# Four of seven key shifts by transfers, and value products shifted after the weighing instead of before

### What does this kernel compute?

```python
offsets = [0, 1, 2, 4, ..., 2048]
pos = arange(s)[:, None] - offsets[None, :]
kg, vg = kh[:, :, clip(pos, 0)], vh[:, :, clip(pos, 0)]
sc = einsum('bhsd,bhskd->bhsk', qh, kg) / sqrt(d)
sc = where(pos >= 0, sc, -inf)
w = softmax(sc, axis=-1)
tele = einsum('bhsk,bhskd->bhsd', w, vg)
```

### What does the change do?

Keys: for the shifts by 2, 4, 16 and 64 partitions (offsets 64, 128, 512 and 2048) a transfer from the ACT queue copies the head's keys from SBUF to SBUF into `j_kf`, one head ahead; PE still shifts the keys for offsets 32, 256 and 1024. Values: instead of shifting V and then weighing it, the far weights of all seven offsets are shifted up by PE (`move_weights`, into the far part of `j_sc`), DVE multiplies V's own rows by them, and PE shifts each product down and adds it to the others in two PSUM slots (`sums`). DVE then copies that sum to `j_pr`, and POOL adds it with the six near products, in six additions a head instead of twelve. The normalised near weights lie in SBUF (`j_near`) instead of in PSUM. The wrapped columns of V come from one matmul of their own. The orders of the offsets change.

```diff
-    ORDER = [32, 0, 64, 1, 128, 2, 256, 4, 512, 8, 1024, 16, 2048]
+    ORDER = [0, 64, 128, 32, 512, 1, 256, 2, 2048, 4, 1024, 8, 16]
+    ORDER_V = [0, 1, 32, 64, 128, 256, 16, 512, 1024, 2048, 2, 4, 8]
     STEPS = 2 * NO
     NEAR = OFFSETS.index(NJ)
     HALF = NJ // 2
+    BY_DMA = [64, 128, 512, 2048]
+    BY_PE = [o for o in OFFSETS if o >= NJ and o not in BY_DMA]
+    NK = 2 * len(BY_PE)
+    NF = NO - NEAR
...
+    sums_step = [STEPS * (f // NF) + NO + ORDER_V.index(NJ << (f % NF)) for f in range(NF * NH)]
+    wrap_step = [STEPS * h + NO - 1 for h in range(NH)]
...
+        KF = [k.sb(f"j_kf{i}", [P, NJ, DH]) for i in range(len(BY_DMA))]
         mx = k.sb("j_mx", [P, NJ])
-        far = k.sb("j_far", [P, NO - NEAR, NJ])
+        near, far = k.sb("j_near", [P, NEAR, NJ]), k.sb("j_far", [P, NF, NJ])
...
+        EVERY = NF + NEAR + 1
+        LAST_FAR = ORDER_V.index(8)
+
+        def place(pos):
+
+            return LAST_FAR if pos == NO else pos + (pos >= LAST_FAR)
...
                 def move(n):
 
-                    u, hf = n // 2, n % 2
-                    h, src, i = u // 14, (K, V)[u // 7 % 2], u % 7
-                    if n >= NSLOT:
+                    h, o, hf = n // NK, BY_PE[n % NK // 2], n % 2
+                    by = o // NJ
+                    if n % NK >= NSLOT:
                         pe.wait_ge(taken, n - NSLOT + 1)
-                        before = n - NSLOT
-                        if before % 14 == 1:
-
-                            pe.wait_ge(wrapped, before // 14 + 1)
-                    pe.matmul(slot[n % NSLOT][:], SH[:, SHIFTS[0] - (1 << i):SHIFTS[0] - (1 << i) + P], src[:, h, columns(hf), :],
+                        if n % NK == NSLOT + 1:
+
+                            pe.wait_ge(wrapped, h + 1)
+                    elif h:
+                        pe.wait_ge(far_taken, h)
+                        pe.wait_ge(taken, NK * h)
+                    pe.matmul(slot[n % NSLOT][:], SH[:, SHIFTS[0] - by:SHIFTS[0] - by + P], K[:, h, columns(hf), :],
                               start=True, stop=True).then_inc(moved, 1)
+
+                def wrap_values(h):
+
+                    pe.wait_ge(taken, NK * h + NK)
+                    pe.matmul(slot[2][:], SH[:, SHIFTS[0] - 1:SHIFTS[0] - 1 + P], V[:, h, columns(1), :],
+                              start=True, stop=True).then_inc(v_wrap, 1)
+
+                def move_weights(h):
+                    pe.wait_ge(far_ready, h + 1)
+                    pe.wait_ge(table, 2)
+                    for i in range(NF):
+                        last = pe.matmul(SC[:, NEAR + i, :], SU[:, 1 << i:(1 << i) + P], far[:, i, :], start=True, stop=True)
+                    last.then_inc(weights_moved, 1)
+
+                def sums(f):
+                    h, i = f // NF, f % NF
+                    by = 1 << i
+                    pe.wait_ge(spread, f + 1)
+                    if i == 0:
+                        pe.wait_ge(taken, NK * h + NK)
+                    for hf in range(2):
+                        last = pe.matmul(slot[hf][:], SH[:, SHIFTS[0] - by:SHIFTS[0] - by + P],
+                                         PR[(EVERY * h + place(ORDER_V.index(NJ << i))) % NPR][:, columns(hf), :],
+                                         start=(i == 0), stop=(i == NF - 1))
+                    last.then_inc(summed, 1)
...
-                    while n < HALVES and half_step(n - NSLOT) < t:
+                    while n < HALVES and half_step(n) - (2 if n % NK else 1) < t:
                         move(n)
                         n += 1
+                    for f in due_in(sums_step, t - 1):
+                        sums(f)
+                    if t in wrap_step:
+                        wrap_values(wrap_step.index(t))
                     for g in due(gate_step, t - 1):
                         outputs(g)
                     for g in due(hidden_step, t):
                         hidden(g)
                     for g in due(turn_step, t):
                         transposes(g)
+                    if t % STEPS == NO and t < STEPS * NH:
+                        move_weights(t // STEPS)
...
+                def fetch_keys(h):
+                    for i, o in enumerate(BY_DMA):
+                        act.dma_start(KF[i][o // NJ:P, :, :], K[0:P - o // NJ, h, :, :]).then_inc(kf_in[i], 16)
+
                 def exponentials(h):
                     act.wait_ge(shifted, h + 1)
                     act.activation(SC[:], SC[:], ACT.Exp, scale=SCALE).then_inc(exped, 1)
-
-                def keep_wrap(h, which):
-
-                    n = 28 * h + 14 * which + 1
+                    if h + 1 < NH:
+                        fetch_keys(h + 1)
...
+                def keep_value_wrap(h):
+                    act.wait_ge(v_wrap, h + 1)
+                    if h:
+
+                        act.wait_ge(weighed, EVERY * h)
+                    act.copy(lead[1][:, 0:HALF, :], slot[2][:]).then_inc(v_wrapped, 1)
+                    act.copy(lead[1][:, HALF:HALF + NJ, :], V[:, h, :, :]).then_inc(v_wrapped, 1)
...
-                    for i in range(1, NO):
-                        n = NO * h + i
-                        pool.wait_ge(weighed, n + 1)
-                        if h or i > 1:
-
-                            pool.wait_ge(folded, (NO - 1) * h + i - 1)
-                        first = PR[(n - 1) % NPR] if i == 1 else acc
-                        dst = K[:, h, :, :] if i == NO - 1 else acc[:]
-                        pool.tensor_tensor(dst, first[:], PR[n % NPR][:], ALU.add).then_inc(folded, 1)
+                    own = [pos for pos in range(NO) if ORDER_V[pos] < NJ]
+                    own = own[:-1] + [NO] + own[-1:]
+                    for m in range(1, NEAR + 1):
+                        pool.wait_ge(weighed, EVERY * h + place(own[m]) + 1)
+                        if h or m > 1:
+
+                            pool.wait_ge(folded, NEAR * h + m - 1)
+                        first = PR[(EVERY * h + place(own[0])) % NPR] if m == 1 else acc
+                        dst = K[:, h, :, :] if m == NEAR else acc[:]
+                        pool.tensor_tensor(dst, first[:], PR[(EVERY * h + place(own[m])) % NPR][:], ALU.add).then_inc(folded, 1)
...
+                def release(i):
+
+                    if i < 0:
+                        return
+                    h, e = i // EVERY, i % EVERY
+                    pos = NO if e == LAST_FAR else e - (e > LAST_FAR)
+                    if pos < NO and ORDER_V[pos] >= NJ:
+                        ve.wait_ge(summed, NF * h + OFFSETS.index(ORDER_V[pos]) - NEAR + 1)
+                    else:
+                        own = [q for q in range(NO) if ORDER_V[q] < NJ]
+                        m = (own[:-1] + [NO] + own[-1:]).index(pos)
+                        ve.wait_ge(folded, NEAR * h + max(1, m))
+
+                for kf in KF:
+                    last = ve.memset(kf[0:SHIFTS[0], :, :], 0.0)
+                last.then_inc(blank, 1)
...
-                        if o >= NJ:
+                        if o in BY_DMA:
+                            i = BY_DMA.index(o)
+                            ve.wait_ge(kf_in[i], 16 * h + 16)
+                            link(ve.tensor_tensor(prod[:], q, KF[i][:], ALU.mult))
+                        elif o >= NJ:
                             for hf in range(2):
-                                n = 28 * h + pos + hf
+                                n = NK * h + 2 * BY_PE.index(o) + hf
                                 ve.wait_ge(moved, n + 1)
                                 ve.tensor_tensor(prod[:, columns(hf), :], q[:, columns(hf), :], slot[n % NSLOT][:],
                                                  ALU.mult).then_inc(taken, 1)
-                            ve.wait_ge(taken, 28 * h + pos + 2)
+                            ve.wait_ge(taken, n + 1)
...
-                    link(ve.tensor_tensor(SC[:, 0:NEAR, :], SC[:, 0:NEAR, :], every(NEAR), ALU.mult))
-                    link(ve.tensor_tensor(far[:], SC[:, NEAR:NO, :], every(NO - NEAR), ALU.mult))
-                    for pos, o in enumerate(ORDER):
-                        i = NO * h + pos
-                        if i >= NPR:
-
-                            old = i - NPR
-                            ve.wait_ge(folded, (NO - 1) * (old // NO) + max(1, old % NO))
-                        w = far[:, OFFSETS.index(o) - NEAR, :] if o >= NJ else SC[:, OFFSETS.index(o), :]
-                        w = w.unsqueeze(2).to_broadcast([P, NJ, DH])
+                    link(ve.tensor_tensor(far[:], SC[:, NEAR:NO, :], every(NF), ALU.mult))
+                    link(ve.tensor_tensor(near[:], SC[:, 0:NEAR, :], every(NEAR), ALU.mult))
+                    ve.sem_inc(far_ready, 1)
+                    for e in range(EVERY):
+                        i = EVERY * h + e
+                        release(i - NPR)
                         dst = PR[i % NPR]
+                        if e == LAST_FAR:
+                            ve.wait_ge(summed, NF * h + NF)
```

(72 more changed lines are left out.)

### What did one profiled run look like?

The page is one execution under the profiler, slowest core; times in us unless marked ns, Lnnn a source line. Parts: engine busy times, 40 slices in busy tenths (PEclk is TensorE's granted clock), DMA queues, the critical chain, the costliest instruction groups (busy, mean ns, idle before and its releaser), DMA issues. The chain is left out here.

```text
span 1426.6 us, 22549 instructions
## 1 busy us (share of the span) xinstructions
PE 1052.3 (74%) x7056; PEld 768.2 (54%) x7056; DVE 1127.4 (79%) x1966; ACT 509.6 (36%) x1023; POOL 591.4 (41%) x444
## 2 busy tenths in 40 slices
PE   5546554564405998999578989989889998477776
PEld 4445543443302446777246666767666776365554
DVE  7879996954597777999698787979797989377776
ACT  4366666200044463333112323333423333133332
POOL 0200000008900157774454535261707081877775
PEclk9878887557757999999889999999999999789998
DMA  8245554998234014553247676867676777277665
GB/s 281 67 177 201 214 198 127 291 333 312 83 119 162 16 59 145 178 180 126 103 133 231 185 234 199 241 191 235 206 220 192 238 215 226 90 212 219 213 207 158
DMA packets 244963, 264.66 MB, mean 186 GB/s; under 512 B 22016, under 2 KB 229248, under 8 KB 242816
## 3 DMA queue, kind: packets, MB, share of 16 engines
q1 hardware_dynamic: 195808, 191.27, 43.1%
q10 hardware_dynamic: 36768, 38.54, 8.1%
q0 software_dynamic: 12288, 33.57, 7.4%
HBM read 166.57 MB, written 96.73 MB: 185 GB/s over the span
## 5 line engine op out<-in xcount | busy, mean ns | idle before, releaser
L1727 POOL TENSOR_TENSOR j_acc<-j_acc,j_pr 128x1024 f32<-128x1024 f32 x80 | 191.2, 2391 | 13.2 <-DVEq L1796 1.4
L1607 PEld LDWEIGHTS j_hp<-j_xT,j_wa 128*128 128x128 f32 x1280 | 157.1, 194 | 9.6 <-issue 5.8
L1607 PE MATMUL j_hp<-j_xT,j_wa 128*128 128x128 f32 x1280 | 157.8, 277 | 0.7 <-issue 0.6
L1880 POOL DMA_INDIRECT m_gt<-slots_out,GIDX x128 | 137.4, 1073 | 41.3 <-issue 38.7
L1107 POOL DMA_INDIRECT slots_in<-g_xr,SIDX x108 | 119.1, 1103 | 65.0 <-issue 64.3
L1727 POOL TENSOR_TENSOR j_acc<-j_pr 128x1024 f32<-128x1024 f32 x8 | 18.8, 2350 | 272.1 <-DVEq L1796 272.1
L1632 PE MATMUL j_slot<-K,SH 128*128 128x512 f32 x224 | 116.1, 636 | 20.6 <-DVE j_prod L1757 11.8
L1765 DVE TENSOR_REDUCE j_sc<-j_prod 128x32 f32<-128x1024 f32 x104 | 127.7, 1228 | 3.6
L1632 PE MATMUL j_slot<-V,SH 128*128 128x512 f32 x224 | 113.7, 627 | 19.1 <-DVE j_pr L1788 14.9
L559 PE MATMUL c_vtp<-ident,c_v 128*128 128x128 f32 x256 | 44.4, 346 | 86.2 <-DVE c_v L486 86.2
L1681 ACT COPY j_ob<-j_op 128x512 f32<-128x512 f32 x80 | 47.0, 587 | 165.5 <-PE j_op L1619 165.5
(11 more groups left out here) (301 smaller groups left out, 2428.0 us busy)
## 6 DMA issues: line engine op xcount, KB each, us to landing
j_wa<-in_L_ffn_W_dram SPq DMA_DIRECT2D x320, 128.0 KB
slots_in<-zero SPq DMA_DIRECT2D x20, 1024.0 KB, 5.9
j_xs<-slots_in SPq DMA_DIRECT2D x80, 256.0 KB, 3.3
j_wb<-in_L_ffn_W_dram SPq DMA_DIRECT2D x160, 128.0 KB, 2.7
slots_out<-j_ob ACTq DMA_DIRECT2D x80, 256.0 KB, 3.1
v_powers<-c_v SPq DMA_DIRECT2D x16, 1024.0 KB, 4.0
e_table<-padded_taps SPq DMA_DIRECT2D x32, 512.0 KB, 7.3
e_table<-v_powers SPq DMA_DIRECT2D x32, 512.0 KB, 6.4
```

What stands on the lines that cost most here:

```text
L1607: last = pe.matmul(hp[b][:, i, own], WA[b][:, t, i, d, :], xT[b][:, d, own], start=(d == 0), stop=(d == KD - 1))
L1727: pool.tensor_tensor(dst, first[:], PR[n % NPR][:], ALU.add).then_inc(folded, 1)
L1880: pool.indirect_dma_start(gt[b][:, n, :], None, o_dram, bass.IndirectOffsetOnAxis(GIDX[:, j, n:n + 1], 0)).then_inc(got[b], 16)
```

### What were the times without the change?

| what | value |
|---|---|
| time, median of 3 runs | 1430.76 us (1425.28 to 1431.29) |
| the profiled execution's own time | 1428.41 us |
| its span | 1426.6 us |
| PE busy | 1052.3 us (74%) |
| DVE busy | 1127.4 us (79%) |
| POOL busy | 591.4 us (41%) |
| ACT busy | 509.6 us (36%) |
| mean granted TensorE clock | 0.876 |
| first key product (line 1757) to start of the last addition (line 1727) | 693.1 to 1235.6 us |

### Faster or slower?

Change in run time: +6.5%.

| | before | after |
|---|---|---|
| time, median | 1431.03 us | 1522.38 us (1521.19 to 1523.79) |
| ratio of after to before | | 1.0646, 95% interval 1.0615 to 1.0678 |
| span of the profiled execution | 1426.6 us | 1521.4 us |
| PE busy | 1052.3 us | 1049.4 us |
| DVE busy | 1127.4 us | 1164.1 us |

The change costs 91 us. PE is no less busy, although 64 half shifts went.

A forecast was written before the change was run, and what follows sets the result against it. It took PE and DVE, both nearly full and waiting on each other for slots, as the bound. Slot waits down 33 us, minus 14 contention, minus 6 new waits, plus 3 shorter tail: about 16 us less, 1415 us, between 1390 and 1441.

The forecast's parts named there:

- PE is left with 58 us less: Experts and attention stage, 540 us: 78 us of key half shifts leave PE, some 20 us of wraps and weight shifts come in.
- Of the slot waits of 41 us, 33 come back: DVE's waits for PSUM slots before key and value products, some 41 us over eight heads, fall by 33.
- 6 us to new waits: Experts and attention stage: waits on moved weights and the far sum were to cost about 6 us.
- DVE's work stays: Per head, single far products save DVE 1.5 us and two copies of the far sum give back about 1.2.
- 14 us of contention with POOL: Two to three more DVE products a head, both operands in SBUF beside GpSimd's additions, take longer: about 14 us in all.
- The strongest way to be slower: Near value and first key products, ten a head, pay 0.7 us each, 56 us against 33 back: about 1452 us; slower 0.22.

### Why was the prediction wrong?

**The main cause.** The time rose by 91 us, from 1431.0 to 1522.4, because the value phase of each of the eight heads (from the softmax to the last weighted product) went from 23.4 to 33.8 us, 83 us in all. In that phase PE has no slack, and had none before: from the first expert matmul that a gate of the phase feeds to the end of the phase it was busy 19.7 of 20.0 us a head before the change and 27.4 of 28.2 us after it (means of heads 1 to 6). It shifts there, and it does the expert matmuls whose gates DVE awaits. V's shifts needed nothing of the softmax: of the 28 matmul records of a head's fourteen half shifts (a half shift moves 16 of the 32 columns), six were made before the softmax ended and ten before that first expert matmul. The summing matmuls that replace them need DVE's weighted products, so all 28 come after it and push the expert matmuls, and with them the gates, back.

Three comparisons show that it is the value part and PE. With the transfers taken off ACT and the near weights put back into PSUM, 31.4 of the 33.8 us stay. Between the kernel with the key part alone (POOL issuing) and that one, the value part alone takes the time from 1455.8 to 1491.7 us and the phase from 25.4 to 31.4 us. With five of seven sums then cut short, and everything else kept, the phase falls to 25.8 us and the kernel from 1491.7 to 1460.4 us: PE's summing work is what that phase waits for. So of the 10.4 us a head, 6.0 come with the value part alone; and of the 91 us, 36 come with it, 31 with ACT's issue of the transfers and the near weights in SBUF together, and 22 with the key part that is left.

How the growth divides is read from the traces and was not isolated by a run. With the transfers off ACT and the near weights in PSUM the stretch above takes 27.4 us instead of 20.0. It has 28 records of shifting instead of 20 (at 0.47 us a record, from four in 1.88 us, an estimate of 4 us), 92 of the experts instead of 82, and a granted clock of 0.90 instead of 0.99. The seven weight moves of a head lie ahead of it: with them left out the phase fell by 0.5 us only, and the time stayed within the intervals (1489.0 and 1491.7 us).

Point by point:

- *PE is left with 58 us less.* This is the step that failed. It counted PE's work over the whole stage and took the value shifts as unchanged, because their number stays; what changed is when they can start, and that was in the phase that PE paces. PE's busy time went from 1052.3 to 1049.4 us. The shifts, wraps and weight moves do fall, from 229.8 to 184.3 us (records of the stage), by 45.5 and not 58 us, but the same expert matmuls rose from 246.3 to 277.8 us, since PE now stands between bursts (87.6 us for gates, 9.4 before) and runs slower behind a pause (mean granted clock 0.839, 0.876 before). And what fell was key shifts: the key phase, from there to the next head's softmax, did not shorten from it (39.6 before, 40.9 after; 37.8 and 38.5 in the two kernels with the key part alone), since DVE sets its pace, busy 35.6 of 39.7 us before and 36.8 of 41.0 after (heads 1 to 6).
- *Of the slot waits of 41 us, 33 come back.* In the stage DVE's waits for slots, 49.1 us and not 41, fell to 18.5, by 30.6, about as forecast. But they were no gain: in their place DVE waited 51.6 us for the Silu ahead of the gate (4.1 before), 26.0 for V's copy and 9.8 for the far sum. The prediction gave only 6 us to new waits.
- *DVE's work stays.* Right: a far value product takes 1216 ns instead of two of 687, the two copies cost 2 x 686 ns a head. DVE's busy time rose by 37 us all the same, most of it by the next point.
- *14 us of contention with POOL.* Right in kind, too small. The stretched near products took 1804 ns on average, 40 x 0.58 = 23 us more, and Q with K 2952 instead of 1845 ns, 9 us more, together 32 us instead of 14. Weights read from PSUM again gave 17 us back. The Trainium skill, "SBUF — State Buffer", section "SBUF: two separate sides", has the pair of ports that DVE and GpSimd share as an exclusive lock, taken by a DVE operation with two SBUF inputs only against a GpSimd operation that reads SBUF. The trace agrees: a product that starts with an addition of 2.35 us takes 3.42 us, and one with its weight in PSUM 1216 ns beside the same additions.
- *Left out of the sum: ACT.* The transfers are issued by ACT, which also makes V's copy, the Silu and the stores. Four issues held it 6.58 us in one head, and a store behind them kept its buffer so long that ACT stood 7.41 us. Issued by POOL the kernel took 1506.9 us, 15.5 less; with the transfers of heads 1 to 7 left out, 1506.7 in a single execution. With the key part alone the same move gave 28 us by the medians, 1484.1 to 1455.8; the two gains do not differ beyond their intervals.
- *Left out of the sum: head 0.* Its transfers have nothing to hide behind: DVE waited 9.4 us for the first two, its key phase took 7.9 us longer, and setting the blank rows of the shifted keys to zero put the first product another 2.1 us back, 10 us together. (The first product came 7.4 us later, but 5.3 of that lie ahead of the stage, where the change does nothing.) The key part alone, with POOL issuing, is 22 us slower than before (ratio 1.0149). Its profiled execution is 29 us longer: 18 us up to the end of head 0's keys (5 of them ahead of the stage), 16 in the value phases, and 8 less in the later key phases.
- *The strongest way to be slower,* ten stretched products a head and 1452 us, named a real cost but the wrong one.

Still open is why the kernel with short sums (1460.4) stays 27 us above the one before. Its profiled execution is 38 us longer: 17 us up to the end of head 0's keys, 19 in the value phases, 8 in the later key phases, and 7 less in the softmaxes; no run shows the cause of the middle two.

### What carries over to other kernels?

Before moving a matmul from an operand to a product, ask what it may now start after: a shift of V can be made ahead of a softmax, a shift of the weighed V cannot, and the phase behind the softmax is where it then queues. Work taken from an engine counts only in the phase in which that engine sets the pace; here 64 half shifts less in the key phase, which DVE paces, shortened it by at most 1.8 us a head. A transfer is not free for the engine that issues it: look at what else stands in that engine's queue, and what the first one of a loop can hide behind.

### What did the runs show of the hardware?

- Issuing four transfers of 256 to 504 KB from SBUF to SBUF held ACT up to 7.0 us in one head, single ones up to 3.8 us. Issued by POOL each took 0.55 us, and those of 448 and 256 KB landed 10.7 and 12.0 us after their issue (medians) instead of 16.2 and 15.4.
- PE idle for 6.54 us was granted 0.52 of its clock in the 5.4 us that followed, its lower level of 1.2 GHz, and the sixteen hidden matmuls took 3.54 us; from 1047.3 us on it was granted 1.00, the 2.4 GHz, and the same matmuls took 1.95.
- A DVE product with both inputs in SBUF that starts with a POOL addition of 2.35 us takes 3.42 us, the addition's time and 1.1 us more, instead of 1218 ns (the longest 3436 ns).
